# The loads of B's tiles 2 to 21 move from SyncE's queue to ScalarE's

### Which function is being tuned?

```python
gate = x @ W_gate.T + 0.5 * (x @ A_gate[i].T) @ B_gate[i].T   # i: the adapter of this batch row
up   = x @ W_up.T   + 0.5 * (x @ A_up[i].T)   @ B_up[i].T
act  = silu(gate) * up
x    = x + act @ W_down.T + 0.5 * (act @ A_down[i].T) @ B_down[i].T
delta = lora_B @ lora_A * 0.5
w_q  = codebook[searchsorted(thresholds, (weight + delta) / scale)] * scale
x    = x + x @ (w_q + delta).T
```

### What does the change do?

Tiles 2 to 21 of B in each group are issued by ScalarE in place of SyncE. ScalarE issues a tile's five transfers right behind its rounding of an even unit of the pairs (k even), after a wait for the split of the tile before; in the first group it also takes over the waits for the gathers. Tiles 0 and 1 of a group, and the tiles of B of the down projection, stay with SyncE.

```diff
--- before.py
+++ after.py
@@ -271,6 +271,18 @@
 
         block = ctx.enter_context(nc.Block())
 
+        def by_row(src, pairs):
+            return src[:, :, pairs, :, :].rearrange("a t c r n -> r (a t c) n")
+
+        def b_parts(engine, src, width):
+
+            engine.dma_start(b_raw[R2, :, 0:width], by_row(src, slice(0, 3))).then_inc(b_loaded, 16)
+            engine.dma_start(b_raw[R3, :, 0:width], by_row(src, slice(1, 4))).then_inc(b_loaded, 16)
+            engine.dma_start(b_raw[R0, B_LO_OF, 0:width], by_row(src, slice(0, 4, 3))).then_inc(b_loaded, 16)
+            engine.dma_start(b_raw[R1, B_LO_OF, 0:width], by_row(src, slice(0, 4, 3))).then_inc(b_loaded, 16)
+            engine.dma_start(b_raw[0:64, 1, 0:width],
+                             src[:, :, 1:3, :, :].rearrange("a t c r n -> (a t c r) n")).then_inc(b_loaded, 16)
+
         @block.sync
         def _(sp):
             def wait(semaphore, value):
@@ -297,18 +309,9 @@
                 wait(x_split, m - 1)
                 sp.dma_start(x_raw[:, j % 2, :], src[:, j, :]).then_inc(x_loaded[j % 2], 16)
 
-            def by_row(src, pairs):
-                return src[:, :, pairs, :, :].rearrange("a t c r n -> r (a t c) n")
-
             def load_b(n, src, width):
-
                 wait(b_split, n + 1)
-                sp.dma_start(b_raw[R2, :, 0:width], by_row(src, slice(0, 3))).then_inc(b_loaded, 16)
-                sp.dma_start(b_raw[R3, :, 0:width], by_row(src, slice(1, 4))).then_inc(b_loaded, 16)
-                sp.dma_start(b_raw[R0, B_LO_OF, 0:width], by_row(src, slice(0, 4, 3))).then_inc(b_loaded, 16)
-                sp.dma_start(b_raw[R1, B_LO_OF, 0:width], by_row(src, slice(0, 4, 3))).then_inc(b_loaded, 16)
-                sp.dma_start(b_raw[0:64, 1, 0:width],
-                             src[:, :, 1:3, :, :].rearrange("a t c r n -> (a t c r) n")).then_inc(b_loaded, 16)
+                b_parts(sp, src, width)
 
             def adapter(g, b):
 
@@ -395,9 +398,6 @@
 
                 def before(c):
 
-                    if 41 <= c <= 5 + 2 * NT and c % 2 == 1:
-                        q = (c - 5) // 2
-                        load_b(g * LN_B + q, b_source(g, q), 2 * P)
                     if 52 <= c <= 73 and (c - 52) % 3 == 0:
                         n = FT + (c - 52) // 3
                         load_b(g * LN_B + n, b_source(g, n), P)
@@ -434,14 +434,6 @@
                         if not done:
                             load_unit(8 + k, half + i * 8,
                                       w_in[bass.ds(i * 16 + (8 + k - U_P), 1), :, :].rearrange("a p n -> (a p) n"))
-                        if k % 2 == 0 and not done:
-                            q = i * 8 + (2 + k // 2)
-                            if first_group and i == 0 and k == 2:
-                                wait(b_early_gathered, 16 * BG)
-                            if first_group and i == 0 and k == 2 * (EARLY - 2):
-                                wait(b_rest_gathered, 16 * BG)
-                            load_b(g * LN_B + q,
-                                   bgu_g[bass.ds(g, 1), bass.ds(q, 1), :, :, :], 2 * P)
                         if k % 4 == 1:
                             gather_d(g, i, k // 4, adapter(g, i * 4 + k // 4))
                         if k % 4 == 3 and not last:
@@ -821,7 +813,7 @@
                     copy(q_acc2[:, 0:width], code[:, MID:MID + 1].to_broadcast([P, width]))
                     copy(q_acc[:, 0:width], code[:, 0:1].to_broadcast([P, width])).then_inc(q_begun, 1)
 
-                def pairs(i, at, b_first=(), ahead=False):
+                def pairs(i, at, b_first=(), ahead=False, rest=False):
                     if ahead:
                         paired(1)
                         act.wait_ge(b_third_last_copied, 16 * 2)
@@ -833,6 +825,17 @@
                         act.wait_ge(unit_done, base + i * 8 + (5 + k))
                         if not late:
                             round_unit(8 + at * 8 + k, half + (i - at) * 4)
+                        if k % 2 == 0 and (k > 0 or not ahead):
+                            q = i * 4 + (2 + k // 2)
+                            if ahead and k == 2:
+                                act.wait_ge(b_early_gathered, 16 * BG)
+                            if at < 4 and k == 2 * (EARLY - 2) - 8 and rest:
+                                act.wait_ge(b_rest_gathered, 16 * BG)
+                            act.wait_ge(b_split, g * LN_B + q + 1)
+                            if at < 4:
+                                b_parts(act, bgu_g[bass.ds(g, 1), bass.ds(q, 1), :, :, :], 2 * P)
+                            else:
+                                b_parts(act, bgu_g[bass.ds(g, 1), q:q + 1, :, :, :], 2 * P)
                         if k == 0:
                             begin_piece(g * NPIECE + i, 256)
                         if k % 2 == 1:
@@ -852,7 +855,7 @@
                 if first:
                     pairs(0, 0, (3,), True)
                     with loop(act, 3) as i:
-                        pairs(i + 1, 0)
+                        pairs(i + 1, 0, rest=True)
                 else:
                     with loop(act, 4) as i:
                         pairs(i, 0)
```

### What did one profiled run look like?

How to read it: one execution, slowest core, us unless ns; L and a number is a source line. 1 busy time by engine, 2 the same in 40 slices (tenths; PEclk the granted TensorE clock), 3 DMA queues, 4 the chain that set the end, 5 groups by cost and what they waited for, 6 DMA issues and landing times.

```text
span 1742.7 us, 28097 instructions
## 1 busy us (share of the span) xinstructions
PE 1731.0 (99%) x7995; PEld 1444.2 (83%) x7995; DVE 1427.7 (82%) x2976; ACT 624.3 (36%) x928; POOL 157.8 (9%) x300
## 2 busy tenths in 40 slices
PE   8999999999999999999999999999999999999999
PEld 6788888888888888888888888888888888888887
DVE  6799887987988897887988897897988887886553
ACT  5343333224433334224333333234333333222331
POOL 5001001011000001011000010011000000000000
PEclk9999999999999999999999999999999999999999
DMA  6766545555555545455555545455544445445553
GB/s 178 228 191 187 174 142 171 161 165 153 178 174 169 178 142 178 147 170 154 176 179 167 167 145 179 155 165 156 162 144 148 144 154 176 146 145 185 193 193 103
DMA packets 177680, 288.60 MB, mean 166 GB/s; under 512 B 22274, under 2 KB 121554, under 8 KB 176674
## 3 DMA queue, kind: packets, MB, share of 16 engines
q1 hardware_dynamic: 164538, 254.81, 46.0%
q0 software_dynamic: 12640, 31.53, 7.4%
q10 hardware_dynamic: 432, 1.57, 0.2%
HBM read 266.00 MB, written 43.71 MB: 178 GB/s over the span
## 4 chain that ended last, share of the span: by engine, by line
PE 95%; SPq 2%; DMA 1%; DVE 1%; issue 0%; ACT 0%; ACTq 0%
PE gate_ps L1362 9%; PE gate_ps L1363 9%; PE gate_ps L1364 9%; PE up_ps L1362 8%; PE up_ps L1364 8%; PE up_ps L1363 8%; PE t_wide L1363 6%; PE t_wide L1362 6%; PE t_wide L1364 6%; PE out_ps L1363 6%; PE out_ps L1362 6%; PE out_ps L1364 6%; PE gate_ps L1392 2%; PE up_ps L1392 2%; PE gate_ps L1509 1%; PE t_wide L1509 1%
## 5 line engine op out<-in xcount | busy, mean ns | idle before, releaser
L671 ACT ACTIVATE w_hi<-w_raw 128x1024 fp32r<-128x1024 f32 (+2 forms) x329 | 330.1, 1006 | 770.6 <-DMA w_raw<-w_in 193.3
L948 DVE TENSOR_TENSOR w_lo<-w_raw,w_hi 128x1024 fp32r<-128x1024 f32 x297 | 363.4, 1224 | 149.2 <-ACT w_hi L671 145.2
L1066 DVE COPY_PREDICATED room<-q_mask,code_ps 128x256 f32<-128x256 uint8 (+1 forms) x840 | 363.4, 483 | 2.9
L1362 PE MATMUL gate_ps<-x_both,w_hi 128*128 128x512 f32 (+1 forms) x704 | 274.2, 390 | 0.2 <-DVE w_lo L948 0.2
L1060 DVE TENSOR_SCALAR q_mask<-room,thr 128x256 uint8<-128x256 f32 (+1 forms) x840 | 273.8, 368 | 0.7
L1363 PE MATMUL gate_ps<-x_both,w_hi 128*128 128x512 f32 (+1 forms) x704 | 274.1, 389 | 0.0
L1364 PE MATMUL gate_ps<-x_both,w_lo 128*128 128x512 f32 (+1 forms) x704 | 273.1, 388 | 0.0
L1362 PE MATMUL up_ps<-x_both,w_hi 128*128 128x512 f32 x664 | 258.6, 390 | 0.9 <-DVE w_lo L948 0.9
L1364 PE MATMUL up_ps<-x_both,w_lo 128*128 128x512 f32 x664 | 258.4, 389 | 0.0
L1363 PE MATMUL up_ps<-x_both,w_hi 128*128 128x512 f32 x664 | 258.3, 389 | 0.0
L1364 PEld LDWEIGHTS gate_ps<-x_both,w_lo 128*128 128x128 f32 x704 | 132.3, 188 | 27.9
(11 more groups left out here) (195 smaller groups left out, 2328.6 us busy)
## 6 DMA issues: line engine op xcount, KB each, us to landing
w_raw<-w_in SPq DMA_DIRECT2D x265, 512.0 KB, 3.8
w_raw<-weff_scratch SPq DMA_DIRECT2D x32, 512.0 KB, 4.2
b_raw<-bgu_gathered SPq DMA_DIRECT2D x170, 96.0 KB, 2.0
b_raw<-bgu_gathered SPq DMA_DIRECT2D x255, 64.0 KB, 2.1
bgu_gathered<-bgu_in SPq DMA_DIRECT2D x24, 352.0 KB
x_scratch<-x POOLq DMA_DIRECT2D x32, 256.0 KB, 3.8
out<-x SPq DMA_DIRECT2D x31, 256.0 KB, 2.1
room<-x_in SPq DMA_DIRECT2D x26, 256.0 KB, 2.9
```

The lines of the kernel that those rows point to most:

```text
L671: return nc.scalar.activation(dst, src, ACT.Copy)
L948: done = nc.vector.tensor_tensor(by_tile(w_lo, c % SLOTS), raw_by_tile(c, last), f32(by_tile(w_hi, c % SLOTS)), ALU.subtract)
L1066: add(lambda: nc.vector.copy_predicated(target, q_mask[:, 2 * (i % 3) + chain, 0:width], code_of.to_broadcast([P, width])), after=0, befor ...
L1362: mm(out_ap, w_hi_ap, m_hi, start=start, stop=False)
```

### How fast was the old version?

| what | value |
|---|---|
| median of 3 runs | 1744.14 us |
| the profiled execution, its span | 1744.3 us, 1742.7 us |
| TensorE busy | 1731.0 us (99%) |
| VectorE busy | 1427.7 us (82%) |
| ScalarE busy | 624.3 us (36%) |
| GpSimd busy | 157.8 us (9%) |
| chain that ended last | PE 95%, SPq 2%, DMA 1%, DVE 1% |
| B tile, rounding on ScalarE (L671) | mean 753 ns, 119 times |
| load of a weight unit (512 KB) | median 3.8 us from issue to landing, 265 times |

### Faster or slower?

New time over old: 1.0031, so close to no change.

The kernel with the change takes 1749.61 us, the median of 8 runs (1746.53 to 1751.73). The kernel before took 1744.22 us beside it (8 runs, 1743.53 to 1744.95). The ratio is 1.0031, with an interval of 1.0022 to 1.004: slower by 5.4 us where about 1 was forecast. The spread has grown too, from 1.4 to 5.2 us. The profiled execution is one of the quicker ones, 1747.48 us, with a span of 1745.9 us where that of before was 1742.7.

The account below looks back on a forecast made before the run. TensorE, busy 99% of the span, was taken to bound the kernel. Tile 3's product 1.6 us late, less some of the 0.9 us second wait, made about 1 us more net: 1745.2 us, range 1742.5 to 1748.5.

Parts of the forecast that it names:

- The steady state absorbs the move: After the first group: five more issues per tile on ScalarE's queue; tile loads about 2 us later, lateness of few us absorbed.
- The one place that hurts: First group, tile 3: issued only behind ScalarE's rounding of the late-loaded even unit; product near 67.7, 1.6 us late.
- The landing: Tile 3, first group: issuing until 63.9, landing 2.2 us later at 66.1, then rounding about 0.85 and split 0.69.
- the strongest way to be slower: Startup: crowded transfers land tile 3 in 6.7 us instead of 2.2, later ScalarE units slip too; 1748.5 us.
- The gain that was hoped for at the second wait: First 80 us: TensorE's second wait for a split B tile, 0.9 us, may shrink because the next units load earlier.

### Why was the prediction wrong?

The main cause is one load of the first group, that of tile 3 of B, the first tile that the change moves. It is issued 5 us later than before and landed 5.0 to 6.5 us after its last issue began, in two traces of the change, so TensorE gets its product 2.8 and 4.6 us late. With this load alone put back on SyncE and all the rest of the change kept, the kernel took 1744.04 us, and the kernel before 1743.83 beside it; with the change it is 1749.61 against 1744.22. ScalarE's standing at the group ends, told below, went with that load too, but with the standing alone removed the kernel still took 1749.53 us.

When TensorE starts the product of tile 3 and that of the next tile, and the span, in the trace of each kernel, and the median time of its runs (us):

| kernel | product of tile 3 | next tile | span | time |
|---|---|---|---|---|
| before | 66.09 | 78.89 | 1742.7 | 1744.22 |
| the change | 68.89 | 80.84 | 1745.9 | 1749.61 |
| the change, a second time | 70.67 | 84.90 | 1749.5 | 1750.50 |
| tile 3 alone back on SyncE | 66.44 | 78.73 | 1742.6 | 1744.04 |
| only the first group's tiles moved | 69.12 | 81.08 | 1744.9 | 1747.24 |
| only groups 1 to 3 moved | 66.81 | 78.65 | 1742.5 | 1744.12 |
| tile 3 issued one step earlier on ScalarE | 68.03 | 79.87 | 1744.5 | 1745.68 |
| the change, ScalarE's code shifted by three increments | 72.10 | 84.05 | 1748.8 | 1749.53 |

However late the next tile is, the whole span is late by as much, and by 1.3 us more at most: behind 81 us TensorE of the kernel before has no wait in which a delay could be made up. The two rows with the first group's tiles alone and with the shifted code hold, like the first of the change, a low clock of TensorE early on (granted 0.62 to 0.66 over 35 to 40 us), before any moved load; they don't separate it from the late tile. Three of the five traces with tile 3 on ScalarE have this fall and none of the three with it on SyncE; whether the change makes it more frequent stays open.

- **The steady state absorbs the move: right.** With only groups 1 to 3 moved the kernel took 1744.12 us. ScalarE's queue issued five transfers of one tile from 603.39 to 607.28 us, and ScalarE's next rounding still waited for TensorE, not for them: 4.47 us, as in the kernel before (4.46).
- **The one place that hurts: right.** The prediction said that ScalarE could issue tile 3 only behind a rounding whose own load is late, and that this tile already stood on TensorE's path, as its split ended at 66.03 and its product began at 66.09. So it was: issued from 60.28 in place of 55.30 us.
- **The landing: mis-sized, and this is the step that failed.** The prediction let the tile land 2.2 us behind its issues, the median over the whole run, and put the product at 67.7. In two traces of the change the tile landed 5.00 and 6.49 us after its last issue began: products at 68.89 and 70.67, though the issues ended at 62.71 and 63.02, before the 63.9 of the prediction. From 60 to 65 us the DMA engines were busy for 96 and 98% there, against 78% in the kernel before, where the tile was rounded 2.8 us after its last issue began; that the crowding makes the landing slow fits and wasn't isolated. A landing of 6.7 us, the run's slowest, had been named as the strongest way to be slower, at 1748.5 us, 1.1 less than was measured; being slower by over 0.2% had a chance of 0.20, so the outcome was seen and not expected. The price of a load must come from its own stretch.
- **The clock: a term left out of the sum.** In the second trace of the change TensorE waited 4.40 us for this tile, and then ran at a granted clock of 0.50 (its 1.2 GHz) through the 70 to 75 us window. From product to product it took 14.23 us (84.90 - 70.67) where 11.95 is usual at full clock (80.84 - 68.89 in the first trace, where the clock stayed up): 2.28 us more. Less the 0.85 that the kernel before lost there itself (12.80 - 11.95), this gives 4.58 + 2.28 - 0.85 = 6.01 us, the lateness of the next tile (84.90 - 78.89). The clocks of all runs agree: the mean granted clock was 0.9981 over the 8 runs of the change and 0.9978 over 6 more, against 0.9990 and 0.9992 in two sets of the kernel before. By a rough estimate from these means, a thousandth of the span, about 2 of the 5.4 us are the clock's; they don't tell whether it fell before 40 us or behind the wait. A wait of 3.06 us for the same tile, with ScalarE's code shifted, left the clock at 1.00. The Trainium skill, "TensorE: Matmul & The Clock Gate", under "HAM oscillation — how this bites in real kernels", has TensorE drop to the lower clock when transfers leave it idle; the 0.50 behind the 4.40 us wait agrees.
- **The gain that was hoped for at the second wait: swallowed.** The prediction took off part of TensorE's 0.91 us wait for the next tile. That wait is gone, but TensorE came to it later by more than that.
- **The group ends: not foreseen, a smaller part.** At the end of each of three groups of the change ScalarE stands 3.6 to 4.1 us between a rounding and an activation, and from the next tile to the end the change loses another 1.25 us (3.2 late in the span, 1.95 at that tile), 0.8 in the second trace. With three semaphore increments added to ScalarE's program this standing was gone, but the time was 1749.53: 1.1 us of waits at the openings of groups came in its place. So it is seen in traces and not shown as a time of its own.

Two things stay open. With the first group alone moved the kernel lost 3.4 us and with the other groups alone 0.3, less together than the 5.4 of the change. About 1 us of the difference is what the change loses behind the next tile (1.25 and 0.8 us in its traces) and neither of these two does; the rest wasn't isolated. The landing of tile 3 alone differed by 1.6 us among four traces (5.00 to 6.62 us). And with tile 3 issued early enough on ScalarE (from 55.87 us) the kernel took 1745.68 us, and the tile was still rounded at 66.09 in place of 62.28; that it now shares the DMA engines with loads that SyncE's queue had kept behind it fits, but wasn't tried.

### What carries over to other kernels?

Before a load moves to another engine's queue, look at what stands ahead of it there: an instruction that waits for a load of its own puts two transfers in a row that ran side by side. Price each landing by the stretch in which it runs, not by the median of the run, and if the engine that sets the end may idle for several microseconds, add what it loses at the lower clock afterwards (2.28 us behind a wait of 4.40 here). Of 79 moved tiles one, the first, carried nearly the whole loss, so look at the start of the kernel by itself.

### What did the runs show of the hardware?

ScalarE's queue issues beside its arithmetic: the first issue of tile 3 ran at 60.28 to 60.62 us, within the rounding of 60.20 to 61.26 that stands ahead of it in the program. So the place "behind the rounding" cost the wait for the rounding's load, and not its 1.06 us. What stands behind the issues does wait for them: in twenty places ScalarE now idles ahead of another rounding (`qa_stack`), 33.5 us in all and 2.0 at the longest, where the kernel before had no such wait.

An issue has no fixed price either: one of the five took 2.43 us on SyncE before the change, and 2.68 on ScalarE with tile 3 issued one step earlier, both in the first group; the medians over the run are 0.3 to 0.5.

Where a program grows, its code may come late; this is inferred, not shown. The timeline of ScalarE in the kernel after, at the end of a group, and the queues of the DMA engines in such a gap (656 to 661 us; packets, MB, share):

```profile
1048.64 0.60 ACT L728 ACTIVATE gated<-gate_ps 128x512 f32<-128x512 f32 x1 [4.13 <-issue]
```

```profile
q14 instruction: 1, 0.01, 0.4%
```

The wait has no releaser in the profile, comes at the same instruction in each of three groups (3.73, 4.13 and 3.58 us), and one packet of the instruction queue falls into the windows of each; in the kernel before, the same instruction followed its rounding without a gap (1041.35, 1042.10 us). With only groups 1 to 3 moved, a gap of 4.4 to 4.5 us stood ahead of another instruction, and with three semaphore increments added to the change there was none. That it is the loading of ScalarE's code is inferred from this. The Trainium skill, "Runtime: NRT & Kernel Launch", under "Instruction fetch mechanics", calls the crossing from one block of code to the next "mostly hidden", and has a branch out of the loaded window stop the engine; here 3.6 to 4.1 us were in plain sight, in a loop, and which of the two they are no run shows.
